# Two-stream transformer layers on one core: half-tile steps in the first and the last turn, and new lists of steps

## The edit

A step may carry an "a" or a "b": then it is done for the first or the second half of the tile alone, with a wait on what was made for that half. The lists use such steps in the first turn of both streams (LN, Z, ST, QP, KP, V, SC, OP) and in their last turn (H, Y, XT, FN and SR too). A halved step on TensorE takes a bank of the ring of its own. A halved projection has matmuls of 128 columns, twice as many of them, where the whole one has 256. All lists of steps are new, the middle ones too, and XB0S and XB1S have moved behind the first masks in GpSimd's list. The number of turns, the data and the loads are as before; the last results are stored in two halves.

```diff
 PE_ORDERS = ("""
-LN01 KP0S QP0S ET1 LN11 ET0 SC0S0 KP0C V0S PT0S10 PT0S00 PO0S1 PO0S0 KP1G V1G OP0S KP1S QP1S LN02 QP0C KP0G
...
+LN01a KP0Sa QP0Sa V0Sa SC0S0a LN01b ET0 ET1 QP0Sb KP0Sb KP0C SC0S0b V0Sb PT0S00 KP1C PO0S0 V0C PT0S10 OP0Sa
+LN11b PO0S1 QP1Sb LN11a OP0Sb LN02a V1Sb QP0Ca KP1Sa SC0C0a LN02b QP1Sa V0G QP0Cb KP1G KP1Sb V1Sa SC0C0b V1C
+SC1S0a V1G PT0C00 KP0G SC1S0b PO0C0 PT0C10 ET0 ET1 OP0Ca PO0C1 V0C PT1S00 OP0Cb PT1S10 PO1S0 PO1S1 LN03a OP1Sa
...
-H13 H11 H12 Y10 Y11 Y12 Y13 XT1 QP1G SC1G0 PT1G01 SC1G1 PT1G00 PO1G0 PT1G11 PT1G10 PO1G1 OP1G
...
+PT0G11 SC1C0b OP0Ga OP1Ca PT0G10 PO0G1 PT1C10 LN13a OP0Gb PO1C1 H10a H11a OP1Cb H12a H13a Y10a Y11a Y12a LN13b
+Y13a H10b XT1a H11b QP1Ga H12b SC1G0 H13b Y10b Y11b Y12b Y13b PT1G00 XT1b QP1Gb SC1G1 PT1G01 PO1G0 PT1G11 PT1G10
+OP1Ga PO1G1 OP1Gb
...
 DVE_ORDERS = ("""
-ST01 ST11 SC0S10 SC0S00 MX0S10 MX0S00 PO0S1 PO0S0 ST01 OP0S ST02 ST11 SC0C10 SC0C00 SC1S00 MX0C10 MX0C00 SC1S10
...
+ST01a ST01b ST11b SC0S00 MX0S00 SC0S10 MX0S10 PO0S0 ST11a OP0Sa ST02a PO0S1 OP0Sb ST02b SC0C00 MX0C00 SC0C10
...
 POOL_ORDERS = ("""
-ST01 ST11 XB1S XB0S SC0S10 SC0S00 ST02 XB0C SC0C10 SC0C00 SC1S00 SC1S10 ST03 XB0M ST12 ST01 XB1C XB0G SC1C00
-SC1C10 SC0S10 SC0S00 ST13 ST04 XB0S XB0C ST02 ST11 XB1M SC0C00 SC0C10 ST03 SC1S10 ST01 XB1G SC1S00 FN0
+ST01a ST01b ST11b SC0S00 SC0S10 XB0S ST11a ST02a XB1S ST02b XB0C SC0C00 SC0C10 SC1S00 SC1S10 ST03a ST03b ST12a
+ST01 XB0M ST12b XB0G XB1C SC1C00 SC1C10 SC0S10 SC0S00 ST13b ST13a ST04 XB0S FN0 ST02 XB0C
...
+ST14 XB1S XB0M ST12a FN1 XB0G SC1C00 ST12b XB1C SC1C10 ST13a ST04a ST04b ST13b XB1M FN0a FN0b XB1G ST14a FN1a
+ST14b FN1b
...
 def parse(word):
+    half = word[-1] if word[-1] in "ab" else ""
+    word = word[:len(word) - len(half)]
     letters = 2 if word[1].isalpha() else 1
-    return (word[:letters], *(int(c) if c.isdigit() else c for c in word[letters:]))
+    return (word[:letters], *(int(c) if c.isdigit() else c for c in word[letters:]), *half)
+
+
+def whole(step):
+
+    return step[:-1] if step[-1] in ("a", "b") else step
+
+
+def halves(step):
+
+    return {"a": (0,), "b": (1,)}.get(step[-1], (0, 1))
 
...
     steps, count = [], {}
     for step in first + middle * (turns - 3) + last:
-        steps.append((step, count.get(step, 0)))
-        count[step] = count.get(step, 0) + 1
+        (tile,) = {count.get((whole(step), t), 0) for t in halves(step)}
+        steps.append((step, tile))
+        for t in halves(step):
+            count[whole(step), t] = tile + 1
...
+    HALVED = {(whole(step), tile) for steps in (PE, DVE, ACTS, POOL, SP) for step, tile in steps if step != whole(step)}
...
+        def made_for(step, tile, parts):
+
+            return [(*step, "ab"[t]) for t in parts] if (step, tile) in HALVED else [step]
+
+        def wait_for(eng, signal, s, step, tile, parts, *job):
+
+            wait(eng, signal, s, *last_of(signal, s, [(one, tile, *job) for one in made_for(step, tile, parts)]))
...
                 if kind == "SR":
-                    wait(sp, finished, s, ("FN", s), tile)
-                    sp.dma_start(o_v[tile * NSTREAM + s], res[s][:]).then_inc(stored[s].sem, 16)
+                    parts = halves(step)
+                    wait_for(sp, finished, s, ("FN", s), tile, parts)
+                    part = slice(parts[0], parts[-1] + 1)
+                    sp.dma_start(o_v[tile * NSTREAM + s][:, part], res[s][:, part]).then_inc(stored[s].sem, 16)
...
-                    wait(act, scaled, s, ("ST", s, n), tile)
-                    for t in range(SUB):
+                        wait_for(act, stored, s, ("SR", s), tile - 1, range(SUB))
+                    wait_for(act, scaled, s, ("ST", s, n), tile, parts)
+                    for t in parts:
                         last = nc.scalar.activation(dst[:, t, :], src[:, t, :], ACT.Identity,
...
-                        last = nc.scalar.activation(qT[s][a][:, k, :], src[:, k, :], ACT.Identity,
+                        last = nc.scalar.activation(qT[s][a][:, k, cols], src[:, k, cols], ACT.Identity,
...
-                    wait(pool, normed, s, ("Z", s, 4), tile)
-                    link(pool.tensor_tensor(res[s][:], res[s][:],
-                                            gamma[:, :].unsqueeze(1).to_broadcast([P, SUB, D]), ALU.mult), 0)
-                    pool.tensor_tensor(res[s][:], res[s][:], beta[:, :].unsqueeze(1).to_broadcast([P, SUB, D]),
+                    wait_for(pool, normed, s, ("Z", s, 4), tile, halves(step))
+                    part = slice(halves(step)[0], halves(step)[-1] + 1)
+                    shape = [P, len(halves(step)), D]
+                    link(pool.tensor_tensor(res[s][:, part], res[s][:, part],
+                                            gamma[:, :].unsqueeze(1).to_broadcast(shape), ALU.mult), 0)
...
-                    wait(dve, scored, s, ("SC", s, a, pair), tile)
+                    wait_for(dve, scored, s, ("SC", s, a, pair), tile, (t,))
...
-                    dve.tensor_tensor(xr[s][:].rearrange("p t d -> p (t d)"), bank(step, tile, "out")[:],
-                                      xb[s][:].rearrange("p t d -> p (t d)"), ALU.add).then_inc(by_dve[s].sem, 1)
+                    part = slice(parts[0], parts[-1] + 1)
+                    dve.tensor_tensor(xr[s][:, part].rearrange("p t d -> p (t d)"),
+                                      bank(step, tile, "out")[:, D * part.start:D * part.stop],
+                                      xb[s][:, part].rearrange("p t d -> p (t d)"), ALU.add).then_inc(by_dve[s].sem, 1)
...
             def project_cols(step, b, w, src, m0=0, chunks=2):
 
-                s = step[1]
+                s, cols = step[1], columns(halves(step))
                 for m in range(chunks):
                     for k in range(KC):
-                        last = nc.tensor.matmul(b[:, m * TOK:(m + 1) * TOK], w[:, k, (m0 + m) * P:(m0 + m + 1) * P],
-                                                src[:, k, :], start=(k == 0), stop=(k == KC - 1))
+                        last = nc.tensor.matmul(b[:, m * TOK + cols.start:m * TOK + cols.stop],
+                                                w[:, k, (m0 + m) * P:(m0 + m + 1) * P], src[:, k, cols], start=(k == 0), stop=(k == KC - 1))
                 last.then_inc(filled[s].sem, 1)
...
-                    a, pair = step[2:]
-                    wait(pe, by_act, s, *last_of(by_act, s, [(("QP", s, a), tile, "proj"), (("KP", s, a), tile, "proj")]))
+                    a, pair = step[2:4]
+                    units = units_of(step)
+                    known = sorted({t for t, k in units})
+                    wait(pe, by_act, s, *last_of(by_act, s, [
+                        (one, tile, "proj") for kind in ("QP", "KP") for one in made_for((kind, s, a), tile, known)]))
                     n = SCORES.index((step, tile))
                     if n >= 1:
-                        (_, rs, ra, rp), its = SCORES[n - 1]
-                        wait(pe, masked, rs, *last_of(masked, rs, [(("SC", rs, ra, t, k), its) for t, k in PAIRS[ra, rp]]))
+                        prior, its = SCORES[n - 1]
+                        rs, ra = prior[1:3]
+                        wait(pe, masked, rs, *last_of(masked, rs, [(("SC", rs, ra, t, k), its) for t, k in units_of(prior)]))
                     g = JOINT[a]
-                    for half, (t, k) in enumerate(PAIRS[a, pair]):
+                    for t, k in units:
+                        half = PAIRS[a, pair].index((t, k))
                         for c in ((k,) if a == "G" else range(KC)):
...
```

More of the change, by code:

```diff
@@ new lines @@
+SC1C0 PT0G01 PT0G11 PT0G10 KP0S PO0G0 PO0G1 PT1C10 SC0S0 V1G PO1C1 OP0G PT1C00 ET1 PO1C0 KP0G PT0S00 OP1C PT0S10
+PO0S0 PO0S1 V1C LN13 OP0S H12 H13 H10 H11 LN02 Y10 QP0C Y11 SC0C0 Y12 Y13 V0G XT1 ET0 QP1G PT0C00 SC1G0 PT0C10
+LN11 PO0C0 PO0C1 V1S PT1G00 OP0C SC1G1 PT1G01 QP1S KP1S LN03 PO1G0 SC1S0 PT1G11 KP1G H00 H03 H01 H02 PT1G10 Y00
+Y01 PO1G1
+""", """
+Y02 Y03 PT1S00 XT0 PT1S10 OP1G QP0G PO1S1 PO1S0 SC0G0 KP1C LN01a OP1S KP0Sa SC0G1 LN01b PT0G01 QP0Sa V0Sa KP0G
+LN12 V0Sb QP1C PT0G11 SC1C0 QP0Sb PT0G10 KP0Sb SC0S0a PT0G00 KP0C SC0S0b PO0G1 PO0G0 PT1C10 PT1C00 V1G PO1C1
@@ L173, in jobs_of @@
         return [("h", "act")]
-    if kind == "OP" or kind == "Y" and step[2:] == (0,):
+    if kind == "OP" or kind == "Y" and step[2:3] == (0,):
         return [("out", "dve")]
@@ L184, in ready_jobs @@
     if step[0] == "Y":
[L185 removed]
+        return ["out"] if step[2:3] == (3,) else []
     return [job for job, taker in jobs_of(step)]
@@ L322, in build @@
         mc_loaded, mg_loaded = loaded("mask_c_loaded"), loaded("mask_g_loaded")
-        stored = loaded("stored")
+        stored = made("stored", SP, "SR", unit=16)
         filled = [Signal(sem(f"bank_filled{s}"),
-                         [(("Y", s), tile, "out") if step[0] == "Y" else (step, tile, job) for step, tile in PE
+                         [(("Y", s, *step[3:]), tile, "out") if step[0] == "Y" else (step, tile, job) for step, tile in PE
```

(86 more changed lines are left out.)

111 lines of the change are left out of this document (55 added, 56 removed).

## The computation

```python
ln_out = layernorm(hidden_states, ln1_s, ln1_b)
q, k, v = jnp.split(ln_out @ w_qkv + b_qkv, 3, axis=-1)
x = hidden_states + merge(attention(q, k, v, ltor_mask)) @ w_ao + b_ao
ln_out = layernorm(x, ln2_s, ln2_b)
q = ln_out @ w_q + b_q
k, v = jnp.split(encoder_states @ w_kv + b_kv, 2, axis=-1)
x = x + merge(attention(q, k, v, cross_mask)) @ w_co + b_co
x = x + gelu(layernorm(x, ln3_s, ln3_b) @ w1 + b1) @ w2 + b2
# second layer: keys and values from encoder_states, no normalization ahead of it
out = grouped_attention(x @ Wq + bq, encoder_states @ Wk + bk, encoder_states @ Wv + bv) @ Wo + bo + x
return (out - mu) * rsqrt(var + EPS) * gamma + beta
```

## Baseline

| | before |
|---|---|
| time, median of 3 (lowest to highest) | 1002.21 us (1001.82 to 1005.66) |
| profiled execution: time, span | 1001.93 us, 1000.2 us |
| TensorE (PE) busy in the span | 917.9 us, 92% |
| VectorE (DVE), ScalarE (ACT), GpSimd (POOL) busy | 621.2 us, 615.6 us, 367.4 us |
| 40 slices of the span, PE busy in tenths | 5689889999999999999999999999999999997774 |
| 40 slices, granted clock in tenths | 9799999999999999999999999999999999998887 |

### One profiled run, no edit

How to read it: one execution, slowest core, us unless ns; L and a number is a source line. 1 busy time by engine, 2 the same in 40 slices (tenths; PEclk the granted TensorE clock), 3 DMA queues, 4 the chain that set the end, 5 groups by cost and what they waited for, 6 DMA issues and landing times.

```text
span 1000.2 us, 27855 instructions
## 1 busy us (share of the span) xinstructions
PE 917.9 (92%) x12062; PEld 748.4 (75%) x12062; DVE 621.2 (62%) x835; ACT 615.6 (62%) x1346; POOL 367.4 (37%) x447
## 2 busy tenths in 40 slices
PE   5689889999999999999999999999999999997774
PEld 4468667888778878888778878888778778775552
DVE  5453683948485783848475783848575772947333
ACT  3367555857657775857657775857757675754422
POOL 1342143253515255243515245143625245153211
PEclk9799999999999999999999999999999999998887
DMA  9200000010001000020001000020001000010000
GB/s 255 71 14 1 2 8 14 2 36 3 22 2 44 22 3 12 2 65 2 12 2 44 22 3 12 2 64 3 12 1 34 22 3 2 2 30 1 1 22 11
DMA packets 30724, 22.22 MB, mean 22 GB/s; under 512 B 14472, under 2 KB 29835, under 8 KB 30603
## 3 DMA queue, kind: packets, MB, share of 16 engines
q1 hardware_dynamic: 27920, 20.43, 7.0%
q10 hardware_dynamic: 2682, 0.01, 0.2%
HBM read 16.24 MB, written 4.19 MB: 20 GB/s over the span
## 4 chain that ended last, share of the span: by engine, by line
PE 79%; DVE 11%; issue 4%; ACT 3%; POOL 2%; DMA 1%; POOLq 0%; SPq 0%; DVEq 0%; ACTq 0%
PE ring L855 25%; PE ring L1016 11%; PE ring L952 10%; PE ring L1000 8%; PE scores L941 6%; PE ring L921 6%; DVE su L788 3%; PE ring L846 3%; DVE mx L787 3%; PE ring L986 3%; PE ring L971 3%; PE ring L990 2%; PE ring L977 2%; DVE su L778 2%; DVE xr L805 1%
## 5 line engine op out<-in xcount | busy, mean ns | idle before, releaser
L787 DVE TENSOR_REDUCE mx<-su 128x16 f32<-128x1024 f32 x128 | 155.0, 1211 | 61.0 <-POOL su L663 60.6
L556 ACT ACTIVATE su<-ring 128x512 f32<-128x512 f32 x256 | 137.5, 605 | 77.5 <-PE ring L952 77.2
L788 DVE TENSOR_TENSOR su<-su,mx 128x1024 f32<-128x1024 f32 x128 | 175.1, 1368 | 4.4
L952 PE MATMUL ring<-ident,su 128*128 128x128 f32 x1024 | 138.0, 282 | 27.5 <-DVE su L788 26.0
L952 PEld LDWEIGHTS ring<-ident,su 128*128 128x128 f32 x1024 | 118.4, 145 | 50.9 <-DVE su L788 39.1
L642 POOL TENSOR_SCALAR negm<-mv 128x2 f32<-128x2 f32 x64 | 12.3, 192 | 328.5 <-DVE mv L765 326.7
L663 POOL TENSOR_TENSOR su<-su,off_c 128x1024 f32<-128x1024 f32 x32 | 75.0, 2365 | 148.1 <-DVE su L778 148.1
L855 PE MATMUL ring<-zT,w 128*128 128x256 f32 x512 | 116.9, 387 | 2.2 <-ACT zT L518 2.2
L1016 PE MATMUL ring<-w,su 128*128 128x256 f32 x512 | 117.2, 381 | 0.0
L855 PEld LDWEIGHTS ring<-zT,w 128*128 128x128 f32 x512 | 98.1, 194 | 18.0 <-ACT zT L518 4.7
L1016 PEld LDWEIGHTS ring<-w,su 128*128 128x128 f32 x512 | 95.7, 190 | 15.5 <-issue 3.3
(11 more groups left out here) (153 smaller groups left out, 1651.1 us busy)
## 6 DMA issues: line engine op xcount, KB each, us to landing
xin<-in_x SPq DMA_DIRECT2D x16, 256.0 KB, 2.9
ein<-in_ctx SPq DMA_DIRECT2D x16, 256.0 KB, 3.4
out<-res SPq DMA_DIRECT2D x16, 256.0 KB, 2.2
w<-in_L_xattn_w SPq DMA_DIRECT2D x2, 1024.0 KB, 6.5
mask_c<-in_mask_Bx1xSxS_ff SPq DMA_DIRECT2D x16, 64.0 KB, 2.9
mask_g<-in_mask_Bx1xSxS_ff SPq DMA_DIRECT2D x16, 64.0 KB, 3.4
w_qkv<-in_L_xattn_w_qkv SPq DMA_DIRECT2D x1, 768.0 KB, 5.5
w_kv<-in_L_xattn_w_kv SPq DMA_DIRECT2D x1, 512.0 KB, 7.4
```

The lines of the kernel that those rows point to most:

```text
L556: nc.scalar.activation(su[s][:, SLOT[step[2:]], n * 512:(n + 1) * 512], bank(step, tile, f"p{n}")[:], ACT.Exp).then_inc(by_act[s].sem, 1)
L787: link(dve.tensor_reduce(top, v, AX.X, ALU.max))
L788: dve.tensor_tensor(v, v, top.unsqueeze(2).to_broadcast([P, 16, SEQ]), ALU.subtract).then_inc(shifted[s].sem, 1)
L952: last = nc.tensor.transpose(b[:, c * P:(c + 1) * P], su[s][:, SLOT[step[2:]], lo:lo + P], ident[:])
```

## On the chip

Faster: a run takes 3.3% less time than it did.

| | before | after |
|---|---|---|
| time, median | 1003.53 us | 970.80 us |
| lowest to highest | 1001.82 to 1005.66 | 969.63 to 971.72 |
| ratio, 95% interval | | 0.9672 (0.9647 to 0.9697) |
| span of the profiled execution | 1000.2 us | 969.8 us |

The account below looks back on a forecast made before the run. The prediction took TensorE to bound the kernel, with time to win at both ends. It summed start 6 + end 12 + clock 2 - cost of halves 1 = 19 us, giving 983 us, range 973 to 993 us.

Parts of the forecast that it names:

- TensorE bounds the kernel: Whole kernel: TensorE is busy 733.1 of the middle 750 us; open time lies mostly in the first and last 125 us.
- The start, 6 us: Head: 5.0 us saved by GpSimd's first-half mask ahead of xb and the earlier maximum, 1 us by halved normalizations.
- The end, a third of 37.4 us of idle time, 12 us: Last 125.2 us: one half's projections run under the other half's chain, saving 12 us of TensorE's idle time.
- The clock, 2 us: Tail: TensorE's clock, 0.87 in the last 125.2 us, drops less, which saves 2 us.
- The price of halves, 1 us: Halved steps: more matmuls at about the same column time; fixed costs of more ACT and DVE instructions cost 1 us.
- the middle, 0: Middle lists: nearly nothing to win from their new order, taken as 0 us.
- The rival of the prediction: Middle turns: the new order loses 3 us in each of five, 15 us, while halves gain only 8 us: 1009 us.
- The strongest way to the other side: Halved steps take more of four banks and await each other's score masks; with middle losses of 15 us, 1009 us.

## Looking back

### Why the prediction was wrong

The prediction was 983 us, 973 to 993; measured were 970.8 us. Direction and mechanisms held in the main; the size of the end was wrong.

**Main cause.** The time is won at the two ends, and three quarters of it at the end: half steps with other work between them fill waits in which TensorE stood still, which also lowered its clock. From the point where stream 0 adds its seventh feed-forward result, the kernel before needs 224.8 us to the end and the changed one 198.3 us. TensorE's idle time in that part fell from 41.2 to 21.4 us and its busy time from 183.6 to 176.9 us. The start, up to stream 0's first feed-forward result, went from 102.5 to 93.7 us. The old first turn with the new lists behind it took 981.9 us (ratio 0.9791, 0.9769 to 0.9812), the new first turn with the old lists behind it 997.3 us (0.9937, 0.9912 to 0.9961).

**TensorE bounds the kernel, and only its idle time and its clock at the ends can be won: right in the main.** Its busy time in the whole span is nearly the same, 917.9 and 918.6 us. That hides two changes: 6.7 us less at the end and 7.7 us more in the six turns between.

**The start, 6 us: near, and for the reason given in its larger term.** The prediction put 5 us on GpSimd's first masks, no longer behind two steps that wait for a bias row, and 1 us on halved normalizations. The start is 8.8 us shorter in the trace; the new first turn by itself gained 6.3 us, as the second turn gives 2.8 us back. With those two steps put back ahead of the masks in the changed kernel, 4.3 us were lost in all and 5.6 us at the first feed-forward result, and VectorE's first maximum started at 35.5 us instead of 31.2 us. The other 3.2 us of the start, halved normalizations among them, were not separated.

**The end, a third of 37.4 us of idle time, 12 us: this is the step that failed.** The idle time that went is 19.8 us, about half of the 41.2 us that TensorE stood still from stream 0's seventh feed-forward result on. The fraction was guessed and not worked out wait by wait. The rows would have let one do so: two waits for the normalized rows of stream 1 (7.3 us) stand under a chain of output add, statistics, a short step on GpSimd, scaling and transposing in which TensorE has nothing else to do. With halves, the other half's matmuls lie there, and 0.2 us of these waits are left. After the last feed-forward result there is no second stream to fill with, and that stretch went from 40.7 to 26.8 us. One half's projections and scores now run while the other half is still in its feed-forward part, which the rows show and no run separates from the other halved steps there:

```profile
937.25 1.12 PE L1007 MATMUL scores<-kbd1G,qT1G 32*64 32x256 f32 x32
938.30 1.16 PE L916 MATMUL ring<-zT,w 128*128 128x128 f32 x8
939.29 3.62 PE L1083 MATMUL ring<-w,su 128*128 128x256 f32 x16
942.75 1.04 PE L1018 MATMUL ring<-ident,su 128*128 128x128 f32 x8
```

These rows of the changed kernel have the grouped scores of the first half (L1007) at 937.25 us, ahead of the last of the second half's feed-forward matmuls (L916, L1083) and ahead of the last feed-forward add at 943.0 us. Before, these scores stood 5 us behind that add.

**The clock, 2 us: too small.** The kernel before, with nothing changed but useless matmuls in TensorE's three longest waits of the last turn, took 997.7 us (ratio 0.9947, 0.9928 to 0.9965): at least 5.3 us are lost to the clock there. It is a lower bound, since behind the second of these waits, 4.64 us long, the clock still fell: 32 records of projections took 9.81 us before, 8.86 us with these fillers and 7.17 us at full clock, when twice as many filled the wait. In the changed kernel TensorE is busy 6.7 us less at the end, at a granted clock of 0.98 instead of 0.93; how much of the 6.7 us is the clock was not separated. The prediction named the clock of 0.87 and never worked out a price from such pairs. The Trainium skill, "TensorE: Matmul & The Clock Gate", section "What's actually happening", says that a gate lets TensorE run at 1.2 or 2.4 GHz by how busy it has been lately. By that rule idle time is paid for twice, and the trace agrees: behind the first of these waits, 2.66 us long, the granted clock was 0.50 and 8 records of projections took 3.78 us, and with the wait filled it was 1.00 and they took 1.99 us.

**The price of halves, 1 us, and the middle, 0: too kind, but small.** The six turns between the two ends took 4.9 us more. Half of it is the new order of the middle part: a turn takes 113.5 us instead of 113.0 us, five times, with the new first turn and with the old one, while the old lists behind the new first turn took 113.0 us. The other 2.4 us lie in the second turn, and they are no cost of the new order alone: the old lists behind the new first turn lost 2.8 us there. The rival of the prediction had put 3 us on each of the five turns. The terms beside what the traces show: start 6 and 8.8 us, idle time of the end 12 and 19.8 us, clock 2 us and 6.7 us less busy time, cost 1 and 4.9 us; in sum 19 and 30.4 us of span.

**Halves or order?** Neither alone. Half steps made one right behind the other in the old order of the last turn took 1010.1 us (ratio 1.0069, 1.0048 to 1.0091), slower than before. The new order with whole steps in the last turn took 1028.2 us. Only the two together, other work between the halves, gave 970.8 us. The strongest way to the other side was that halves wait for each other's banks and score masks. The first of these two kernels shows such waits for banks: its projections waited 7.4 us from 870 us on for ScalarE and VectorE to have read a bank, and the kernel as a whole lost 6.9 us. Its waits for score masks are small, 1.3 us against 0.8 us. In the changed kernel no such wait of the projections is left at the end. How fast the best order of whole steps would be stays open.

### What to carry to other kernels

- Where two streams fill each other's waits, look at the stretch in which one of them has run out: the chain of small steps stands bare there, and halving a tile lets the tile's other half stand in for the missing stream. It pays only if the order puts that other half's work into the chain.
- Size such a gain wait by wait from the rows of that stretch, and count the clock too: compare the same matmuls behind a wait and in a busy stretch.
- In an in-order queue, a step that waits for a late load and isn't needed yet (here the residual plus bias row) should not stand ahead of one that is.

### What the runs showed of the hardware

The granted clock fell within a wait of 2.66 us, to 0.50 (1.2 GHz) in the 6 us behind it (8 records of 128x256 in 3.78 us). With the wait filled it stayed at 1.00 (2.4 GHz), and the same records took 1.99 us. So the clock is won back by work of no use: 24 matmuls of about 0.45 us each, which nobody reads, made the whole kernel 5.3 us faster. Twice as many kept the clock at 1.00 behind the longer wait too, but ran beyond the waits, and the time was that of the kernel before. One float32 matmul stands as two records (5 of these matmuls are the "x10" of a row), so what is read as "x8" in a row is four matmuls of the program.
